# Chunked cross-attention on one core: probabilities transposed as 32x32 squares on VectorE and moved by DMA, instead of on TensorE

**Trace summary.** One profiled execution on the slowest core, in us unless ns is written; L12 is line 12 of the kernel. 1 busy time (PEld: TensorE's weight loads), 2 busy tenths in 40 slices (PEclk: granted clock), 3 DMA queues, 4 the chain that ended last, 5 costly groups with the idle time before them and its releaser, 6 DMA issues.

```text
span 2054.9 us, 103948 instructions
## 1 busy us (share of the span) xinstructions
PE 2009.0 (98%) x44556; PEld 1731.5 (84%) x44556; DVE 1567.0 (76%) x2006; ACT 1358.1 (66%) x1852; POOL 1448.8 (71%) x746
## 2 busy tenths in 40 slices
PE   8899999999999999999999999999999999999994
PEld 6788888888888888888888888888888888888883
DVE  4677777877877877777778778778778778777776
ACT  4456666666676676676676667666766766766765
POOL 4566677777677777777777776767777777776765
PEclk9999999999999999999999999999999999999997
DMA  4233333333342442342333333433333323423423
GB/s 116 66 97 87 85 97 99 102 117 91 111 117 84 112 123 84 107 123 89 107 111 101 107 108 94 117 98 104 117 93 109 117 86 112 121 84 107 124 75 129
DMA packets 246985, 212.22 MB, mean 103 GB/s; under 512 B 48816, under 2 KB 181168, under 8 KB 246960
## 3 DMA queue, kind: packets, MB, share of 16 engines
q1 hardware_dynamic: 246960, 211.88, 35.5%
HBM read 111.16 MB, written 33.55 MB: 70 GB/s over the span
## 4 chain that ended last, share of the span: by engine, by line
PE 96%; DVE 1%; issue 1%; POOL 1%; ACT 0%; DMA 0%; SPq 0%; ACTq 0%; POOLq 0%; DVEq 0%
PE proj L303 36%; PE scores L303 35%; PE scores L393 10%; PE att L434 9%; PE att L412 4%; PE proj L412 3%; POOL res L913 0%; DMA bias_out<-b_out_dram 0%; DVE soft L692 0%; DVE stats L730 0%; POOL soft L896 0%; DVE o_lo L679 0%; DVE top L700 0%; DVE res L849 0%; ACT res L565 0%
## 5 line engine op out<-in xcount | busy, mean ns | idle before, releaser
L890 POOL TENSOR_TENSOR soft<-soft,top 128x1024 f32<-128x1024 f32 x256 | 494.8, 1933 | 398.4 <-DVE top L700 398.3
L896 POOL TENSOR_TENSOR soft<-soft,inv_total 128x1024 f32<-128x1024 f32 x256 | 487.9, 1906 | 136.4 <-DVE inv_total L708 136.3
L692 DVE TENSOR_TENSOR soft<-scores,key_neg 128x1024 f32<-128x1024 f32 x256 | 312.2, 1220 | 156.7 <-PE scores L393 151.4
L704 DVE TENSOR_REDUCE total<-soft 128x16 f32<-128x1024 f32 x256 | 312.3, 1220 | 57.3 <-ACT soft L548 43.4
L303 PE MATMUL proj<-ctx_hi,w_in_lo 128*128 128x512 f32 x1022 | 337.9, 412 | 2.3 <-ACT softT L544 1.6
L544 ACT ACTIVATE softT<-att 128x1024 f32<-128x1024 f32 x128 | 131.1, 1025 | 299.8 <-PE att L412 299.7
L303 PE MATMUL proj<-ctx_hi,w_in_hi 128*128 128x512 f32 x1022 | 321.6, 396 | 0.0
L303 PE MATMUL proj<-ctx_lo,w_in_hi 128*128 128x512 f32 x1022 | 321.0, 395 | 0.0
L700 DVE TENSOR_REDUCE top<-soft 128x16 f32<-128x1024 f32 x256 | 312.4, 1220 | 8.8
L559 ACT ACTIVATE o_hi<-att,bias_in 128x512 fp32r<-128x512 f32 x254 | 160.7, 684 | 211.4 <-PE att L434 211.4
L548 ACT ACTIVATE soft<-soft 128x1024 f32<-128x1024 f32 x256 | 269.8, 1054 | 20.2 <-POOL soft L890 19.5
(11 more groups left out here) (75 smaller groups left out, 3437.5 us busy)
## 6 DMA issues: line engine op xcount, KB each, us to landing
v<-v_new SPq DMA_DIRECT2D x512, 128.0 KB, 2.4
mask<-mask_dram SPq DMA_DIRECT2D x128, 256.0 KB, 3.4
x_raw<-x_dram SPq DMA_DIRECT2D x64, 512.0 KB, 4.2
out_dram<-res SPq DMA_DIRECT2D x64, 512.0 KB, 2.7
ctx_raw<-ctx_dram SPq DMA_DIRECT2D x63, 512.0 KB
key_mask<-mask_dram SPq DMA_DIRECT2D x128, 64.0 KB, 3.0
res<-w_in_t_dram SPq DMA_DIRECT2D x3, 256.0 KB, 6.1
res<-w_in_t_dram SPq DMA_DIRECT2D x1, 768.0 KB, 7.0
```

The lines of the kernel that those rows point to most:

```text
L692: nc.vector.tensor_tensor(soft[l][:, hf].rearrange("p r c g k -> p r (c g k)"), scores[:, :, hf * cols:(hf + 1) * cols], key_neg[:, hf].re ...
L704: nc.vector.reduce_sum(total[:, l, hf, :], per_softmax(soft[l][:, hf]), AX.X).then_inc(totalled, 1)
L890: nc.gpsimd.tensor_tensor(per_softmax(soft[l][:, hf]), per_softmax(soft[l][:, hf]), top[:, l, hf, :].unsqueeze(2).to_broadcast([P, SOFTMAX ...
L896: nc.gpsimd.tensor_tensor(per_softmax(soft[l][:, hf]), per_softmax(soft[l][:, hf]), inv_total[:, l, hf, :].unsqueeze(2).to_broadcast([P, S ...
```

**Timings so far.**

- median of 3 runs: 2056.57 us
- profiled execution, its own time / its span: 2056.69 us / 2054.9 us
- PE (TensorE matmul) busy: 2009.0 us, 98%
- DVE (VectorE) busy: 1567.0 us, 76%
- ACT (ScalarE) busy: 1358.1 us, 66%
- POOL (GpSimd) busy: 1448.8 us, 71%
- mean granted TensorE clock: 0.989
- L412 transposes in the chain that ended last: 4% (into att) + 3% (into proj)
- L544 ACT, emptying the transposes: 131.1 us for 128 of the 256 (1025 ns each)
- L700, L704 DVE maxima and sums, 1024 elements per partition: 1220 ns each
- L666 DVE, 512 elements per partition from one source in SBUF: 417 ns each
- DMA v<-v_new: 512 issues of 128 KB, 2.4 us to landing

**Computes.**

```python
# x, ctx: (16, 256, 2048); per layer l: W_in (768, 256), W_out (256, 256)
def layer(x, ctx, mask, W_in, b_in, W_out, b_out):
    t = ctx.transpose(0, 2, 1)
    q, k, v = (t @ W.T + b for W, b in split3(W_in, b_in))   # to (N, 32 chunks, 64, 8 heads, 32)
    s = einsum('bnqhd,bnkhd->bnhqk', q, k) / sqrt(32) + where(mask_of_keys > 0, 0, -1e9)
    o = einsum('bnhqk,bnkhd->bnqhd', softmax(s, -1), v).reshape(N, T, C)
    out = ((o @ W_out.T + b_out).transpose(0, 2, 1)) * mask + x
    return (out - mean(out, time)) / sqrt(var(out, time) + 1e-5)
x = layer(x, ctx, mask, layer 0's weights)
x = layer(x, ctx, mask, layer 1's weights)
```

**Patch.**

- The transposes on TensorE, the identity matrix and ScalarE's `store_softT` go. VectorE transposes all 32x32 squares of a unit's probabilities in place (`transpose_soft`, 2048 elements per partition), and eight DMAs of 32 partitions x 4 KB (`move_softT`) carry each square to the partitions of its keys.
- Values stay where ScalarE stores them; the four DMAs of `move_values` go. Value projections now go through the `proj` banks instead of the `scores` banks, and ScalarE stores them at the start of the next unit.
- On TensorE the attention of unit u-2 comes before the scores of unit u. On VectorE `transpose_soft` of unit u-1 comes ahead of the masking of unit u, and both parts of `o_lo` ahead of the sums.
- Scores, the key mask and the softmax buffers are laid out in two sides of 32 keys, so that the softmax's operations have one more dimension; attention output is laid out by chunk parity, and read back in order by the output projection.

```diff
-        soft = [sb(f"soft{l}", [P, HALVES, ROW_TILES, HALF_PAIRS, KT, CHUNK]) for l in range(LAYERS)]
-        softT = [sb(f"softT{l}", [P, HALVES, 2, HALF_PAIRS, ROW_TILES, CHUNK]) for l in range(LAYERS)]
+        soft = [sb(f"soft{l}", [P, SIDES, HALVES, ROW_TILES, HALF_PAIRS, KT, SQ]) for l in range(LAYERS)]
+        softT = sb("softT", [P, SIDES, HALVES, ROW_TILES, HALF_PAIRS, KT, SQ])
...
+            def move_softT(u, l):
+                sp.wait_ge(transposed, u + 1)
+
+                reached(sp, att_filled, u)
                 for c in range(2):
-                    for g in range(KT):
-                        sp.dma_start(v_sb[l][g * CHUNK:(g + 1) * CHUNK, :, c, :],
-                                     v_new[c * CHUNK:(c + 1) * CHUNK, :, g, :]).then_inc(v_moved, 16)
+                    for q in range(SIDES):
+                        for k in range(SIDES):
+                            src, dst = c * CHUNK + q * SQ, c * CHUNK + k * SQ
+                            sp.dma_start(softT[dst:dst + SQ, q], soft[l][src:src + SQ, k]).then_inc(softT_moved[l], 16)
...
             def fill_v(u, l, half):
 
-                reached(pe, masked, 2 * u)
+                pe.wait_ge((k_stored, q_stored)[half], 2 * u + 2)
                 project_values(l, half)
...
-                pe.wait_ge(v_stored, 2 * u + 2)
+                reached(pe, masked, 2 * u)
                 reached(pe, w_taken, TAKEN + 2 * u - 4)
...
             def attend(u, l):
...
+                pe.wait_ge(softT_moved[l], 128 * ((u - l) // 2 + 1) if isinstance(u, int) else 64 * (u - l) + 128)
+
+                reached(pe, o_lo_stored, 2 * u)
+                reached(pe, v_stored, 2 * u + 2)
...
             def pe_unit(i, l):
                 u = 2 * i + l
-                if exists(u - 1, UNITS):
-                    for hf in range(HALVES):
-                        transposes(u - 1, 1 - l, hf)
+                attend(u - 2, l)
                 score(u)
-                if exists(u - 2, UNITS):
-                    attend(u - 2, l)
...
             def mask_scores(u, l, hf):
                 dve.wait_ge(scores_filled, u + 1)
 
-                reached(dve, probsT_filled, 2 * u - 3 + hf)
...
+                if exists(u - 2, UNITS):
+                    dve.wait_ge(softT_moved[l], 64 * (u - l))
...
+            def transpose_soft(u, l):
+                dve.wait_ge(divided, 2 * u + 2)
+                flat = soft[l][:, :, :, :, :, :, :].rearrange("p s f r c g k -> p (s f r c g k)")
+                nc.vector.transpose(flat, flat).then_inc(transposed, 1)
...
                 for l in layers:
                     u = 2 * i + l
+                    if exists(u - 1, UNITS):
+                        transpose_soft(u - 1, 1 - l)
                     for hf in range(HALVES):
                         mask_scores(u, l, hf)
                         maxima(u, l, hf)
...
                     if exists(u - 2, UNITS):
-                        store_o_lo(u - 2, l, 0)
+                        for g in range(KT):
+                            store_o_lo(u - 2, l, g)
                     sums(u, l, 0)
                     invert(u, l, 0)
-                    if exists(u - 2, UNITS):
-                        store_o_lo(u - 2, l, 1)
                     sums(u, l, 1)
                     invert(u, l, 1)
...
```

More of the change, by code:

```diff
@@ L42 @@
 SOFTMAXES = HALF_PAIRS * HEADS
+SQ = 32
+SIDES = CHUNK // SQ
 SCALE = float(HEAD_DIM) ** -0.5
@@ L87, in build_attention @@
         k_sb = sb("k", [P, KT, BLK])
-        v_new = sb("v_new", [P, PAIRS, KT, P])
-        v_sb = [sb(f"v{l}", [P, PAIRS, 2, P]) for l in range(LAYERS)]
-        soft = [sb(f"soft{l}", [P, HALVES, ROW_TILES, HALF_PAIRS, KT, CHUNK]) for l in range(LAYERS)]
-        softT = [sb(f"softT{l}", [P, HALVES, 2, HALF_PAIRS, ROW_TILES, CHUNK]) for l in range(LAYERS)]
+        v_sb = [sb(f"v{l}", [P, PAIRS, KT, P]) for l in range(LAYERS)]
+        soft = [sb(f"soft{l}", [P, SIDES, HALVES, ROW_TILES, HALF_PAIRS, KT, SQ]) for l in range(LAYERS)]
+        softT = sb("softT", [P, SIDES, HALVES, ROW_TILES, HALF_PAIRS, KT, SQ])
         top = sb("top", [P, LAYERS, HALVES, SOFTMAXES])
@@ L121, in build_attention @@
         scores = pb("scores", [P, ROW_TILES, BLK])
-        att = pb("att", [P, KT, BLK])
+        att = pb("att", [P, 2, BLK])
         proj = pb("proj", [P, 2, BLK])
-        probsT = [t[:, :, :].rearrange("p c (j r q) -> p c j r q", r=ROW_TILES, q=CHUNK) for t in (att, proj)]
+        scored = scores[:, :, :].rearrange("p r (s f x k) -> p r s f x k", s=SIDES, f=HALVES, k=SQ)
+        att_of = att[:, :, :].rearrange("p c (g x) -> p g c x", g=KT)
         stage = res[:, :, :, :].rearrange("p a k t -> p (a k t)")
@@ L143, in build_attention @@
         mask_loaded = [sem("mask0_loaded"), sem("mask1_loaded")]
-        v_moved, out_stored = sem("v_moved"), sem("out_stored")
-        ident_ready, consts_ready = sem("ident_ready"), sem("consts_ready")
+        softT_moved, out_stored = [sem(f"softT{l}_moved") for l in range(LAYERS)], sem("out_stored")
+        consts_ready = sem("consts_ready")
         first_w_hi_ready, first_w_lo_ready = sem("first_w_hi_ready"), sem("first_w_lo_ready")
@@ L186, in out_bank, with half_of, per_softmax, by_side @@
         def out_bank(u, m):
-            return scores[:, m if isinstance(u, int) and u == UNITS - 2 else 2 + m, :]
+            if isinstance(u, int) and u >= UNITS - 3 and u != UNITS - 2:
+                return proj[:, m, :]
+            return scores[:, 2 + m, :]
         def exists(index, count):
             return not isinstance(index, int) or 0 <= index < count
+        def half_of(t, hf):
+            return t[:, :, hf].rearrange("p s r c g k -> p s (r c g k)")
+        def per_softmax(t, hf):
+            return t[:, :, hf].rearrange("p s r c g k -> p (r c g) s k")
+        def by_side(t, hf):
+            return t[:, :, hf].rearrange("p s r c g k -> p s (r c g) k")
+        def per_key(t):
+            return t.unsqueeze(1).unsqueeze(3).to_broadcast([P, SIDES, SOFTMAXES, SQ])
+        def by_chunk(t):
+            return t.rearrange("p (c x) -> p c x", c=2)
+        def in_order(t):
+            return t.rearrange("p (c j q) -> p j c q", c=2, q=CHUNK)
         def reached(eng, semaphore, count):
@@ L233, in sp_block @@
                 if exists(r + 2, BLOCKS):
-                    sp.wait_ge(key_neg_ready, r + 2)
+                    sp.wait_ge(key_neg_ready, SIDES * (r + 2))
                     load_key_mask(r + 2)
-                if exists(r + 1, BLOCKS):
-                    move_values(2 * r + 2, 0)
-                if norm1:
+                if not exists(r + 1, BLOCKS):
+                    store_out(r - RES_RING, norm1_done, r - RES_RING + 1)
+                move_softT(2 * r + 1, 1)
+                if norm1 and exists(r + 1, BLOCKS):
                     store_out(r - RES_RING, norm1_done, r - RES_RING + 1)
@@ L271, in _ @@
             load_mask(0, 0)
-            sp.wait_ge(key_neg_ready, 1)
+            sp.wait_ge(key_neg_ready, SIDES)
             load_key_mask(1)
@@ L350, in fill_qk @@
                 if m == 0:
-                    reached(pe, softT_stored, 2 * u - 2)
+                    reached(pe, v_stored, 2 * u - 1 + bank)
                 else:
@@ L359, in fill_v @@
             def fill_v(u, l, half):
-                reached(pe, masked, 2 * u)
+                pe.wait_ge((k_stored, q_stored)[half], 2 * u + 2)
                 project_values(l, half)
             def fill_out(u, l, m):
-                if exists(u + 1, UNITS):
-                    pe.wait_ge(masked, 2 * u + 6 if exists(u + 2, UNITS) else 2 * UNITS)
+                if not isinstance(u, int) or u < UNITS - 3:
+                    pe.wait_ge(masked, 2 * u + 6)
+                elif u == UNITS - 3:
+                    pe.wait_ge(v_stored, 2 * UNITS)
+                elif u == UNITS - 2:
+                    pe.wait_ge(masked, 2 * UNITS)
                 else:
-                    pe.wait_ge(w_taken, TAKEN + 2 * u - 1 + m)
+                    pe.wait_ge(w_taken, TAKEN + 2 * u - 3 + m)
                 pe.wait_ge(o_lo_stored, 2 * u + 2)
@@ L374, in fill_out @@
                 passes(out_bank(u, m),
-                       [(w[:, k, m * P:(m + 1) * P], o[:, k, :]) for w, o in
+                       [(w[:, k, m * P:(m + 1) * P], in_order(o[:, k, :])) for w, o in
                         ((w_out_lo[l], hi), (w_out_hi[l], lo), (w_out_hi[l], hi)) for k in range(KT)],
@@ L395, in score @@
                 mm.then_inc(scores_filled, 1)
[L397 to L415, removed]
@@ L426, in attend @@
                 pe.sem_inc(pe_waited)
                 for p in range(PAIRS):
[L428 to L431, removed]
+                    for g in range(KT):
+                        col = (g * PAIRS + p) * CHUNK
+                        for c in range(2):
+                            keys = slice(c * CHUNK, (c + 1) * CHUNK)
                             for rt in range(ROW_TILES):
@@ L454, in pe_unit @@
```

(77 more changed lines are left out.)

75 lines of the change are left out of this document (21 added, 54 removed).

**Forecast.** The prediction took VectorE to bound the kernel, a pair of units taking 31.8 us, 0.7 us more. Sum: 2056.6 + 40 (some 58 blocks) - 10 (first five) + 5 (last unit) = 2092 us, range 1985 to 2145 us.

**Outcome.** New time over old: 1.117, so slower.

The changed kernel takes 2297.2 us (median of 4 runs, 2290.82 to 2300.05) against 2055.81 us before: a ratio of 1.117, 95% interval 1.114 to 1.120. That is slower by 241 us. The forecast had said slower by 36 us, with 2145 us as the upper end of its range.

What follows compares the result with a forecast made beforehand.

Steps and rivals of the forecast that it cites:

- The step that failed: Pair of units on VectorE: 17.8 us for layer 1 plus 14.0 us for layer 0, 31.8 us, 0.7 us more than before.
- this place: VectorE's layer-1 unit: the transpose queued right behind the second statistics and ahead of the next masking, estimated at 2.25 us.
- TensorE's gain: Transposes off TensorE: 2.3 us less per pair, 28.8 instead of 31.1 us if TensorE stayed the bound, which was not expected.
- The chain of the layer-1 unit: VectorE, first masking to end of second statistics: 15.6 us, plus 2.25 us for the transpose, 17.8 us.
- The forecast's other side: Faster VectorE transpose, 1.3 us: a pair takes 29.9 us, the kernel about 1980 us; chance of faster 0.36.
- small terms: Five blocks before the second statistics begin gain about 2 us each; the last unit's path grows about 5 us.
- The layer-0 unit: On VectorE the transpose waits for the second divide, 11.7 us after the first masking; with 2.25 us it makes 14.0 us.
- over 8 us of slack: The eight DMAs per unit that move the squares lie off the path, except in the last unit, with over 8 us spare.

**Why the forecast had the direction and missed the size.**

**The step that failed.** The forecast added up a pair of units as 17.8 us for layer 1 and 14.0 us for layer 0, 0.7 us more than before, and put everything else that the change does to a pair at nothing. A pair took 34.8 us, 3.7 us more than before. The second instruction for the key mask added 1.8 us to the layer-1 unit, TensorE's low clock added 1.5 us to the layer-0 unit, and that unit would without it have taken 13.7 us and not 14.0: 1.8 + 1.5 - 0.3 = 3.0 us for a pair, some 174 us over the 58 pairs that the forecast counted. The ends of the sequences, which it also left out, are about 35 us more. The forecast was 205 us too low.

**Main cause of the loss.** The change moved the limit from TensorE to VectorE's in-order list, at the place where that list had no room: the layer-1 unit grew from 15.6 to 19.6 us, 2.3 us by the transpose and 1.8 by the key mask, while the layer-0 unit gave back only 0.3 us (15.5 to 15.2). The transpose of layer 1 (2.30 us) was queued behind statistics that wait for GpSimd's residual add. The same transpose put ahead of those statistics, with nothing removed, brought the kernel from 2297 to 2074.6 us; with the transposes left out altogether it took 2073.0 us (one run each). So almost the whole avoidable cost of the transposes is the place of one of them. Of these 223 us some 2.2 us a pair are the place itself, and 1.45 us a pair the clock, which came back with it. The forecast knew this place and had priced it; what it lacked are the two terms above.

**TensorE's gain is real but not enough alone.** The forecast said that taking the transposes off TensorE would leave it 28.8 us of work for a pair of units, and that VectorE would then be the bound. That was right: TensorE's share of the chain that ended last fell from 96% to 29%, and at the full clock its work for a pair measured 29.1 us (with layer 1's transpose moved).

**The chain of the layer-1 unit.** The forecast took 15.6 us (mask, maximum, shift, exponential, sum, divide, residual add, statistics) plus an estimated 2.25 us for the transpose, 17.8 us. The transpose took 2.30 us, and with the key mask built in one instruction the unit took 17.8 us. The forecast's other side, a transpose at about 0.6 ns per element, is out: it took 1.12 ns, also above the 0.81 ns of the operation that took 417 ns for 512 elements. Its small terms came near: the first five pairs together took 12 us less than before (forecast 10), and the tail behind the last masking 6.5 us more (forecast 5).

**First missed term: the key mask.** The forecast named what the change adds and left out that the key mask's addend is now built by two VectorE instructions instead of one. The first takes 0.28 us. The second took up to 2.04 us for the same 256 elements, because GpSimd's shift had begun between their starts and it ended only just behind the shift. This made the layer-1 unit 19.57 us instead of 17.8. With one instruction of 512 elements, which begins before the shift and takes 0.42 us, the kernel took 2159.3 us (one run), 138 us less, of which 1.8 us a pair are the key mask and most of the rest the clock in about two fifths of the layer-0 units. The Trainium skill, SBUF — State Buffer, section "Who interferes with whom", says that VectorE in a mode with two ports and GpSimd exclude each other for a whole instruction, and that whoever issues first has the ports. By that rule, the trace agrees: the second instruction ended 0.15 us behind the shift's end (1073.42 and 1073.27 us). No run varied the ports themselves, so the end times are the evidence here.

**Second missed term: TensorE's clock.** Value projections now share the PSUM banks of the query and key projections, so the second waits for ScalarE's second query store, which stands in ScalarE's list behind an exponential that waits for GpSimd. TensorE idled 3.0 us in each layer-0 unit, and the granted clock over the 3.7 us behind it was 0.55. The value and output projections took 6.0 instead of 4.4 us, and the unit 15.2 instead of 13.7. With 24 superfluous matmuls per pair filling that idle time the kernel took 2207.5 us, 90 us less. The forecast named neither this wait nor the clock. The Trainium skill, TensorE: Matmul & The Clock Gate, section "HAM oscillation — how this bites in real kernels", describes a loop in which TensorE waits for a DMA in every round and starts the next round at the lower clock. The trace agrees with such a fall, here behind a wait for ScalarE. Where the wait was shortened to 0.9 to 1.7 us (by moving the transpose) or filled with matmuls, the clock was 1.00 in the same place. In between it went either way: with the key mask in one instruction a wait of 2.16 us was followed by a clock of 0.60 over 3.7 us, and one of 2.21 us by 1.00; no run shows what decides.

**The two gains cross.** The savings of the single edits do not add: 138, 90 and 223 us are 451 us together, and the loss was 241. Each edit on the layer-1 unit also gave TensorE's clock back in the layer-0 units (54 and 55 of 56 with the transpose moved or left out, 22 of 56 with the single key mask), because TensorE's wait in them became shorter.

**The layer-0 unit.** The forecast put the transpose on the path there as well: 11.7 us until the second divide, plus 2.25. Without it the unit took 13.70 us, with it 13.72 us at full clock, because VectorE would otherwise wait 2.25 us for the scores. That term was nil in cost; that 14.0 us is near 13.7 is luck.

**Third missed term: the ends of the sequences.** After every fourth block VectorE aggregates the statistics. Before, that made a layer-1 unit 17.1 us instead of 15.5, and the next layer-0 unit took 14.1 instead of 15.5: TensorE caught up. Now VectorE is the limit, nothing is caught up, and the unit at the end of a sequence takes 21.2 us instead of 19.6, often followed by a slower layer-0 unit (16.4 us). Four blocks took 124.5 us before; now 141.5 us in the mean (138.9 to 143.2), of which four ordinary pairs are 139.1. That is some 2.5 us per sequence beyond the pairs, about 35 us over the 14 sequences in the steady state.

**The sum, as measured.** 3.7 us x 57 pairs = 211 us; ends of sequences about 35; the first five pairs together 12 us less, the first masking 3.5 us earlier, the tail behind the last masking 6.5 us longer: 211 + 35 - 12 - 3.5 + 6.5 = 237 us. The spans of the two profiled executions differ by 237.7 us, the medians by 241.

**What is open.** With the key mask in one instruction, TensorE's wait filled with matmuls and the transposes left where the change puts them, the kernel took 2131 us, 39 us above the forecast of 2092. Its trace bounds the shares. The layer-0 units average 14.17 us instead of 13.7 (some 26 us over 56 units), and the first five pairs took 160.8 us, against 155.1 with the single key mask and no filling: these 32 us are put down to the filling. The layer-1 unit at the end of a sequence took 19.4 us instead of 17.8 (some 23 us over 14 sequences). Without the filling's 32 us the kernel would take about 2100 us, an estimate; that it comes near 2092 is in part luck, since the ends of the sequences, left out of the forecast, and a layer-0 unit 0.3 us shorter than forecast offset each other. The forecast also gave the DMAs over 8 us of slack. In the changed kernel TensorE waited for them 22 times, 20.6 us in all, and they hold 0% of the chain that ended last.

**What the idea is worth.** With the key mask in one instruction and layer 1's transpose ahead of the statistics the kernel took 1997.6 us, 2.9% less than before. The pair is then 29.8 us, with VectorE's list almost without a gap in the layer-1 unit and TensorE busy 29.15 us of it, so both are near their limit.

**What to carry to other kernels.**

When work moves to an engine that runs an in-order list, look for the wait in that list which it can fill, and put it ahead of the instruction that waits: here the same 2.3 us cost nothing in front of a wait (the layer-1 unit took 17.4 us with it there and 17.4 us without any transpose) and the full price behind it. Count every instruction that the change touches, also the ones that only get another layout: one instruction split in two can let another engine in between. And when the bound leaves TensorE, price its new idle times twice, once as idle time and once as the slower clock behind them.

**What the runs showed of the hardware.**

- A VectorE tensor-scalar of 256 f32 elements per partition with one source in SBUF took 0.28 us when no GpSimd instruction was under way at its start, and up to 2.04 us when a GpSimd tensor-tensor had started just before it. The other way round it is milder: in the kernel with the single key mask and the moved transpose, GpSimd's shift that starts 0.17 us into that instruction (1066.81 against 1066.64 us) took 2.03 instead of 1.92 us.
- VectorE's 32x32 transpose of 2048 f32 elements per partition, in place, took 2.30 us, 1.12 ns per element; the masking took 1.23 us for 1024. With the transpose moved and the key mask in one instruction it ran beside GpSimd's residual add with neither slowed: 2.30 and 2.38 us, as when apart.
- More work on TensorE made the kernel faster: with 24 more matmuls per pair, in TensorE's idle time, the kernel took 2207.5 us, 90 us less.
- TensorE's granted clock over the 3.7 us behind a wait was 0.55 after 3.03 us of idleness, 0.60 after 2.16 us, and 1.00 after 2.21 us and after 1.7 us.
